# A transformer layer on one core: products in pairs, another order of tasks, and half of the keys' transfers issued by ScalarE

## The chip, the core and the metric

The kernel runs on one core of a Trainium2 chip. The core has TensorE (PE) for matmuls, VectorE (DVE), ScalarE (ACT) and GpSimd (POOL) for elementwise work, and SyncE (SP), which here only issues transfers. The metric is the device time of one execution in microseconds (us), as the median of several runs. Shares and timelines come from one profiled execution.

## The reference

One pre-norm layer over 16 batches of 512 rows with 256 columns: latent attention with 8 heads, then a feed-forward block with ternary weights.

```python
c_q = h_t @ W_DQ + b_DQ
c_kv = h_t @ W_DKV + b_DKV
...
k_r = h_t @ W_KR + b_KR          # one for all heads
q = concatenate([q_c, q_r]); k = concatenate([k_c, k_r])
attn = softmax(q @ k.T / sqrt(160))
o = attn @ v_c
x = x + (o @ W_O + b_O)          # attention over layernorm(x)
...
h = relu(layernorm(x) @ Wq1.T + b1)   # Wq: rounded to -1, 0, 1
x = x + (h @ Wq2.T + b2)
```

## The kernel before

The batches go through a pipeline of 20 steps, s = -2 to 17. In step s the kernel computes the scores, exponentials and output of attention for batch s, prepares the keys of batch s+2, takes the row maxima of batch s+1, and does the feed-forward block of batches s-1 and s-2. Steps 2 to 13 are a hardware loop of two steps, run six times; the others are written out.

A step has 32 slots. Slots 0 to 15 are the first group of four heads (gr 0), 16 to 31 the second; within a group four slots each belong to one block of 128 keys (kt 0 to 3). In each slot TensorE does one matmul of scores into bST (L898) and one of score maxima into bMX (L910), which runs LEAD slots ahead. ScalarE takes the exponential of bST into E (L542), and VectorE the maximum of bMX (L694). Both have two banks, so TensorE waits for an eviction two slots back. POOL adds blocks of E into esum (L469) for the softmax sums.

Further work is hung into the slots by tables. TASKS_A holds the preparation: X0 and X1 transpose the normalised input (L934), K makes the latent vectors (L939), G0, G1 and GB the queries' weights times the latents, for the first four heads, the last four, and a bias row (L945, L946), V the values (L949), R the maxima as rows (L953). All of them go through the one bank bGA: each waits until ScalarE, and for K and the G tasks then VectorE, has read it (ga_free). TASKS_F holds the output projection O0 and O1 (L968), the transposes T0 and T1 (L974), the hidden layer H0 to H7 (L980, L981) and the result Y0 to Y3 (L989, L990), all through the one bank bGF. VectorE's places are in V_AT: (slot, 0) is ahead of that slot's maximum, (slot, 1) behind it. S_AT and G_AT do the same for ScalarE (the normalisations "ln", "ln2") and POOL ("pow" is the reciprocal root for ln, "pow2" for ln2; H4 and so on make the low part hl at L449).

The sums of a group (L872, L874: eight matmuls of 32 columns, two passes each) and the products E times V (L883: four matmuls of 32 columns for each kt) are TensorE's narrow work. The products are spread, one every fourth slot. After the sums VectorE transposes them ("LT"), takes reciprocals ("rec"), transposes back ("back") and multiplies the output ("un").

When G0 or G1 has been read into gst as a high and a low part, SyncE copies it to the key tensor KS in twelve transfers of 64 KB (L371), and a thirteenth brings the rows of GB by way of a scratch tensor in memory (L375). The maxima of that group wait for all thirteen (ks_in), and the next use of gst does too. In the step before the first scores (s = -1), the other weights are prepared between the slots (other_weights), the feed-forward ones among them: magnitudes summed, scaled, clipped, rounded, transposed.

Of the kernel before, what the change touches and what calls it, by code (L numbers as in the profile page):

```python
# [11 lines left out]
P = 128  # L12
# [12 lines left out]
V_AT = {"LT1": (1, 0), "rec1": (1, 1), "H4": (2, 0), "back1": (2, 0), "un1": (2, 1), "G1": (3, 0),  # L25
# [36 lines left out]
def layer_kernel(nc, x, W_DQ, b_DQ, W_UQ, b_UQ, W_DKV, b_DKV, W_UK, b_UK, W_UV, b_UV, W_QR, b_QR, W_KR, b_KR,  # L62
# [22 lines left out]
    with ctx:  # L85
# [14 lines left out]
        ones32 = sb("ones32", [P, 32])  # L100
        neghalf = sb("neghalf", [P, NT])
# [44 lines left out]
        ob = sb("ob", [P, 2, D])  # L146
# [21 lines left out]
        gcol = X0f[:, 922:924]
        grec = X0f[:, 924:926]
        negmagic = X0f[:, 926:927]  # L170
        X1f = x2[1][:, :, :].rearrange("p t d -> p (t d)")
        wqr = X1f[0:DC, 0:256]
        bot = X1f[:, 256:512]
        brow = X1f[0:H, 512:896].rearrange("h (k p) -> h k p", k=3)
        b1row = X1f[0:H, 896:1024]
        wabs = hid[:, :, :].rearrange("p f s -> p (f s)")
        onehot = un[0:H, :, :].rearrange("k g s -> k (g s)").rearrange("k (h p) -> k h p", h=H)

# [152 lines left out]
        def _(sp):  # L331
# [51 lines left out]
            def step(st):  # L383
# [13 lines left out]
                if st.ffn:  # L397
                    send(st, 0)
                    send(st, 1)
# [620 lines left out]
```

## Time and profile before

| | |
|---|---|
| three timed runs, us | 1063.87, 1065.94, 1066.99 |
| profiled execution: its time, its span, us | 1064.33, 1062.1 |
| busy, share of span | PE 89%, DVE 67%, POOL 55%, ACT 51% |
| TensorE clock granted | 0.979 on average |
| DMA, mean over the span | 56 GB/s |

The span goes from the first to the last instruction. A share is an average over the whole span: TensorE's ends are modelled and overlap, so that the distance from one start to the next tells more than the busy time. In a timeline row the columns are start, duration, engine, line, operation, output and inputs, shapes, and the number of pieces put together; a bracket at the end gives the idle time of the engine ahead of it and what ended it.

### The profile page before, as it was taken

Reading aid. Unit: us, or ns where it says so; the run is one execution under the profiler, and the core shown is the slowest. Engines: PE = TensorE matmul, PEld = TensorE weight load, DVE = VectorE, ACT = ScalarE, POOL = GpSimd, SP = SyncE. Lnnn points to the kernel's source line nnn. Section 1 sums busy time; section 2 is a strip of 40 time slices with the busy share of each in tenths; the row PEclk is TensorE's granted clock in tenths of the full one; section 3 lists DMA queues with packets and bytes.
Section 4 is the critical chain, followed back from the end, with each engine's and each line's share of the span. In section 5 each row is a group of like instructions: output and inputs, shape, how many; then the busy total and the mean of one; then the engine's idle time right before and its main releaser. Section 6 shows DMA issues by size and latency. Waiting matters only on the chain.

```text
span 1062.1 us, 17255 instructions
## 1 busy us (share of the span) xinstructions
PE 943.7 (89%) x5034; PEld 566.4 (53%) x5034; DVE 714.9 (67%) x1361; ACT 545.7 (51%) x966; POOL 587.2 (55%) x450
## 2 busy tenths in 40 slices
PE   4487899899999989899998989999998989999897
PEld 2154344565656555465555555565655646564566
DVE  2366658767677676867677676767777676764364
ACT  2234446555555555646465555555465555646432
POOL 1003535737486674737576573747576473759550
PEclk9988989999999999999999999999999999999998
DMA  7212212112021213112131312202121311110100
GB/s 180 74 43 63 72 38 72 39 44 77 25 78 48 81 38 86 44 34 76 28 82 43 86 38 66 64 25 77 37 82 38 91 38 46 56 47 2 40 14 27
DMA packets 51927, 59.39 MB, mean 56 GB/s; under 512 B 9920, under 2 KB 37376, under 8 KB 51808
## 3 DMA queue, kind: packets, MB, share of 16 engines
q1 hardware_dynamic: 51872, 58.80, 20.4%
q14 instruction: 39, 0.32, 0.1%
q8 instruction: 16, 0.26, 0.1%
HBM read 21.28 MB, written 8.91 MB: 28 GB/s over the span
## 4 chain that ended last, share of the span: by engine, by line
PE 66%; DVE 16%; issue 6%; ACT 5%; SPq 2%; DMA 2%; POOL 1%; DVEq 0%; ACTq 0%; POOLq 0%
PE bMX L910 9%; PE bST L898 9%; PE bU L883 9%; PE bGF L989 5%; PE bGF L990 5%; PE bGF L980 4%; DVE shift L694 4%; PE bGF L981 3%; PE bL L872 3%; PE bGA L939 3%; PE bL L874 3%; PE bGF L968 3%; DVE hh L781 2%; SPq L371 2%; ACT xln L547 2%
## 5 line engine op out<-in xcount | busy, mean ns | idle before, releaser
L694 DVE TENSOR_REDUCE shift<-bMX 128x1 fp32r<-128x512 f32 x512 | 346.9, 687 | 179.1 <-PE bMX L910 176.0
L542 ACT ACTIVATE E<-bST 128x512 f32<-128x512 f32 x512 | 295.5, 595 | 282.5 <-PE bST L898 271.2
L910 PE MATMUL bMX<-KS,CQX 98*128 98x512 f32 x512 | 232.0, 457 | 35.9 <-DVE shift L694 21.2
L469 POOL TENSOR_TENSOR esum<-E 128x512 f32<-128x512 f32 x128 | 162.9, 1285 | 129.3 <-ACT E L542 127.6
L898 PE MATMUL bST<-CQS,KS 106*128 106x512 f32 x512 | 229.3, 450 | 0.0
L898 PEld LDWEIGHTS bST<-CQS,KS 106*128 106x128 f32 x512 | 97.5, 191 | 147.8 <-issue 70.5
L469 POOL TENSOR_TENSOR esum<-esum,E 128x512 f32<-128x512 f32 x128 | 163.5, 1289 | 22.5 <-ACT E L542 22.5
L449 POOL TENSOR_TENSOR hl<-hid,hh 128x512 fp32r<-128x512 f32 x116 | 152.9, 1328 | 22.3 <-DVE hh L781 22.3
L910 PEld LDWEIGHTS bMX<-KS,CQX 98*128 98x128 f32 x512 | 100.1, 197 | 85.8 <-DVE shift L694 50.6
L472 POOL TENSOR_TENSOR x<-x,b2row 128x1024 f32<-128x1024 f32 x16 | 38.3, 2395 | 191.4 <-ACT yln L555 191.4
L883 PE MATMUL bU<-E,V 128*32 128x512 f32 x1024 | 139.8, 618 | 0.0
L989 PE MATMUL bGF<-w2T,hh 128*128 128x256 f32 x464 | 116.4, 288 | 6.5 <-POOL hl L449 3.3
L612 ACT ACTIVATE hid<-bGF,b1col 128x512 f32<-128x512 f32 x119 | 81.9, 689 | 72.9 <-PE bGF L981 72.8
L990 PE MATMUL bGF<-w2T,hl 128*128 128x256 f32 x464 | 115.9, 287 | 0.0
L781 DVE CAST hh<-hid 128x512 fp32r<-128x512 f32 x128 | 99.5, 777 | 15.0 <-ACT hid L612 15.0
L980 PE MATMUL bGF<-yh,w1T 128*128 128x512 f32 x238 | 98.2, 413 | 12.0 <-DVE yl L778 10.4
L989 PEld LDWEIGHTS bGF<-w2T,hh 128*128 128x128 f32 x464 | 90.4, 195 | 9.3 <-issue 7.7
L981 PE MATMUL bGF<-yl,w1T 128*128 128x512 f32 x238 | 93.9, 395 | 0.0
L990 PEld LDWEIGHTS bGF<-w2T,hl 128*128 128x128 f32 x464 | 90.6, 195 | 2.3
L738 DVE STREAM_TRANSPOSE un<-bL 128x512 f32<-128x512 f32 x32 | 23.0, 718 | 60.6 <-PE bL L874 60.6
L980 PEld LDWEIGHTS bGF<-yh,w1T 128*128 128x128 f32 x238 | 44.9, 189 | 34.8 <-DVE yl L778 14.4
L968 PE MATMUL bGF<-M,un 128*128 128x256 f32 x248 | 59.6, 383 | 1.9 <-DVE un L748 1.6
(157 smaller groups left out, 1076.3 us busy)
## 6 DMA issues: line engine op xcount, KB each, us to landing
KS<-gst SPq DMA_DIRECT2D x384, 64.0 KB
xln<-in_L_attn_h_t SPq DMA_DIRECT2D x16, 512.0 KB, 4.2
x<-in_L_attn_h_t SPq DMA_DIRECT2D x16, 512.0 KB, 3.7
out<-ob SPq DMA_DIRECT2D x64, 128.0 KB, 1.7
CQS<-CQX SPq DMA_DIRECT2D x16, 192.0 KB, 2.5
E<-in_L_ffn_W SPq DMA_DIRECT2D x2, 1024.0 KB, 6.0
E<-in_L_attn_W_O SPq DMA_DIRECT2D x1, 1024.0 KB
gscr<-grow SPq DMA_DIRECT2D x16, 32.0 KB
```

Of the source, the lines that this page charges most:

```text
L449: g.tensor_tensor(hl[:, f, :], hid[:, f % 4, :], hh[:, f, :], ALU.subtract).then_inc(hl_done, 1)
L469: g.tensor_tensor(esum[:, j, :], first, E[:, kt, j, :], ALU.add).then_inc(es_done, 1)
L542: a.activation(E[:, kt, j, :], ST[n % 2][:, :], ACT.Exp, scale=SCALE).then_inc(e_done, 1)
L694: v.reduce_max(shift[p][:, t, KM + head:KM + head + 1], MX[m % 2][:, :], AX.X).then_inc(mx_done, 1)
L781: v.tensor_copy(hh[:, i, :], hid[:, i % 4, :]).then_inc(hh_done, 1)
L883: last = mm(U[j * DC:(j + 1) * DC, :], V[p][:, kt, :], E[:, kt, j, :], start=(kt == 0), stop=(kt == NT - 1))
L898: mm(ST[n % 2][:, :], KS[st.par][:, gr * G + j, kt * P:(kt + 1) * P], CQS[st.par][:, :], start=True, stop=True).then_inc(st_full, 1)
L910: mm(MX[m % 2][:, :], CQX[p][:, t * P:(t + 1) * P], KS[p][0:KM, head, :], start=True, stop=True).then_inc(mx_full, 1)
L980: mm(bk[:, :], w1T[:, k, f], yh[:, k, :], start=(k == 0), stop=False)
L981: last = mm(bk[:, :], w1T[:, k, f], yl[:, k, :], start=False, stop=(k == KD - 1))
L989: mm(bk[:, 0:D], hh[:, f, q], w2T[:, f, :], start=(f == 0), stop=False)
L990: last = mm(bk[:, 0:D], hl[:, f, q], w2T[:, f, :], start=False, stop=(f == NF - 1))
```

## The change

The tables are new (TASKS_A, TASKS_F, V_AT, S_AT, G_AT), and LEAD is 5. The products run in pairs: kt 0 and 1 of a group in its slot 8, kt 2 and 3 right behind the sums of that group, in slot 16 or in slot 0 of the next step. The second matmul of a G task takes all 128 rows, with A2's first 64 rows set to zero once. GB comes ahead of G0. Of the twelve transfers of a group SyncE issues six and ScalarE six, three each in slots 2 and 4 (G1) and 18 and 19 (G0). ScalarE waits for VectorE's half of the G task ahead of each three. The addition of battn on POOL moves from slot 29 to slot 1 of the next step. The result has four staging tiles in place of two. The feed-forward weights are loaded in s = -1 into hid, yln and x2 and prepared in s = 0 (inner_weights): ScalarE sums their magnitudes in slots 0 and 2, VectorE scales and clips them in slots 6 to 13, and TensorE and ScalarE turn them in slots 14 to 29; what remains in s = -1 is called output_weights.

On VectorE the statistics of ln2 stood at (12, 1) before, ahead of K's halves at (14, 0), and Y0's eviction at (13, 1).

The core of the diff:

```diff
-TASKS_A = {1: "G1", 3: "V", 9: "X0", 11: "X1", 13: "K", 16: "G0", 18: "GB", 30: "R"}
-TASKS_F = {0: "H4", 2: "H5", 4: "H6", 6: "H7", 8: "O0", 10: "O1", 12: "Y0", 14: "Y1", 16: "Y2", 18: "Y3",
-           20: "T0", 22: "T1", 24: "H0", 26: "H1", 28: "H2", 30: "H3"}
-LEAD = 4
+TASKS_A = {1: "G1", 4: "V", 8: "X0", 10: "X1", 12: "K", 14: "GB", 16: "G0", 29: "R"}
+TASKS_F = {2: "H4", 4: "H5", 6: "H6", 8: "H7", 10: "O0", 12: "O1", 14: "Y0", 17: "Y1", 18: "Y2", 20: "Y3",
+           21: "T0", 22: "T1", 23: "H0", 25: "H1", 27: "H2", 29: "H3"}
+LEAD = 5
...
+        "O0": (11, 0), "K": (13, 0), "O1": (13, 0), "ln2 stats": (13, 1), "Y0": (15, 0), "GB": (15, 0),
+        "ln2 nmr": (16, 0), "LT0": (16, 1), "rec0": (16, 1), "back0": (16, 1), "G0": (17, 0), "un0": (17, 0),
...
+KEYS_AT = (("G1", 1, 2, 2), ("G1", 1, 3, 4), ("G0", 0, 2, 18), ("G0", 0, 3, 19))
...
             def keys(p, gr):
-                for j in range(G):
+
+                for j in range(2):
...
                     p = 1 - st.par
 
                     sp.wait_ge(ga_free, a_index(st, "G1") + 1)
-                    sp.dma_start(CQS[p][0:3 * DC, :].bitcast(F32), CQX[p][0:3 * DC, :].bitcast(F32)).then_inc(cqs_in, 16)
-                    sp.wait_ge(g_sent, (s + 2) * 16)
                     key_rows(p, 1)
                     keys(p, 1)
-                if st.ffn:
-                    send(st, 0)
-                    send(st, 1)
-                if st.a:
-
-                    sp.wait_ge(ga_free, a_index(st, "G0") + 1)
-                    keys(st.par, 0)
-                if st.ffn:
-                    send(st, 2)
+                    sp.dma_start(CQS[p][0:3 * DC, :].bitcast(F32), CQX[p][0:3 * DC, :].bitcast(F32)).then_inc(cqs_in, 16)
+                if not st.full and s == -1:
+                    at = loads(w_f)
+                    at(w1n.rearrange("p (n d) -> p n d", n=NF), W1.rearrange("(n p) d -> p n d", p=P))
+                    for i in range(KD):
+                        at(w2n[i], W2[i * P:(i + 1) * P, :])
                 if st.a:
                     made, read = a_index(st, "GB") + 1, (s + 1) * N_KS * 16
                     sp.wait_ge(ga_free, made)
                     wait(sp, ks_in[1], read)
                     sp.dma_start(gscr[st.par].rearrange("a h s -> h a s"), grow[:, :, :].bitcast(F32)).then_inc(g_sent, 16)
                 if st.ffn:
-                    send(st, 3)
+                    send(st, 0)
+                if st.a:
+
+                    sp.wait_ge(ga_free, a_index(st, "G0") + 1)
+                    keys(st.par, 0)
+                    sp.wait_ge(g_sent, (s + 3) * 16)
+                    key_rows(st.par, 0)
+                if st.ffn:
+                    for t in range(1, NT):
+                        send(st, t)
                 if st.sm:
-                    if not st.full and s == 0:
-                        sp.wait_ge(su_act, 12)
-                        sp.wait_ge(su_dve, 7)
-                        sp.wait_ge(su_pe, 12)
-                        sp.wait_ge(aw_done, 1)
+                    if not st.full and s == 1:
+                        sp.wait_ge(turn_done, 8)
                     if st.ffn:
                         sp.wait_ge(y_free, (s - 2) * NT + NT)
                     sp.dma_start(x2[st.par][:, :, :],
                                  x[bass.ds(s, 1)].rearrange("a (t p) d -> p (a t) d", p=P)).then_inc(xr_in, 16)
-                if st.a:
-                    sp.wait_ge(g_sent, (s + 3) * 16)
-                    key_rows(st.par, 0)
...
+                    if st.out and n == G_AT["battn"]:
+                        pool.wait_ge(xr_in, s * 16)
+                        g.tensor_tensor(x2[1 - st.par][:, :, :], x2[1 - st.par][:, :, :],
+                                        battn[:, None, :].broadcast_to([P, NT, D]), ALU.add).then_inc(xb_done, 1)
...
+                    for task, p, j, at in KEYS_AT:
+                        if n == at and st.has_a(task):
+                            keys(st, task, st.par if p == 0 else 1 - st.par, j)
...
+
+            def keys(st, task, p, j):
+                gr = int(task[1])
+                act.wait_ge(ga_free, a_index(st, task) + 1)
+                for k in range(3):
+                    act.dma_start(KS[p][k * DC:(k + 1) * DC, gr * G + j, :].bitcast(F32),
+                                  gst[j * DC:(j + 1) * DC, k % 2, :].bitcast(F32)).then_inc(ks_in[gr], 16)
...
+            def inner_weights(n):
+
                 if n == 0:
+                    act.wait_ge(w_f, 16 * N_F)
+                    a.activation(hh[:, 0:4, :].rearrange("p f s -> p (f s)"), w1n, ACT.Abs,
+                                 accum_out=gsum[:, 0:1]).then_inc(abs_done, 1)
+                if n == 2:
+                    a.activation(hh[:, 4:6, :].rearrange("p f s -> p (f s)"), w2n[0], ACT.Abs,
+                                 accum_out=gsum[:, 1:2]).then_inc(abs_done, 1)
+                    a.activation(hh[:, 6:8, :].rearrange("p f s -> p (f s)"), w2n[1], ACT.Abs,
+                                 accum_out=wsum[:, 7:8]).then_inc(abs_done, 1)
...
                     if n == 0 and st.out:
                         sums(s - 1, 1)
+                        product(s - 1, 1 - st.par, 1, 2)
+                        product(s - 1, 1 - st.par, 1, 3)
                     if n == 16 and st.sm:
                         sums(s, 0)
-                    if n == 1 and st.out:
-                        product(s - 1, 1 - st.par, 1, NT - 1)
-                    if n >= 5 and n % 4 == 1 and st.sm:
-                        product(s, st.par, (n - 5) // 16, (n - 5) // 4 % NT)
+                        product(s, st.par, 0, 2)
+                        product(s, st.par, 0, 3)
+                    if n in (8, 24) and st.sm:
+                        product(s, st.par, n // 16, 0)
+                        product(s, st.par, n // 16, 1)
                     if not st.full and s == -1:
-                        other_weights(n)
...
-                    last = mm(GA[:, :], A2[W:2 * W, c:c + P], T2[W:2 * W, :], start=False, stop=True)
+                    last = mm(GA[:, :], A2[:, c:c + P], T2[:, :], start=False, stop=True)
```

The order on TensorE around the first group's sums (slot 16). Before, from bL (the sums) on; bU is the product, bST the scores, bMX the maxima:

```order
688 L872 MATMUL bL<-esum,ones 32x512 x4
689 L874 MATMUL bL<-E,ones 32x512 x4
690 L898 MATMUL bST<-CQS,KS 128x512
691 L256 REGISTER_ALU
692 L910 MATMUL bMX<-KS,CQX 128x512
693 L879 REGISTER_ALU
694 L883 MATMUL bU<-E,V 32x512 x4
695 L898 MATMUL bST<-CQS,KS 128x512
```

And in the changed kernel:

```order
665 L907 MATMUL bL<-esum,ones 32x512 x4
666 L909 MATMUL bL<-E,ones 32x512 x4
667 L914 REGISTER_ALU
668 L918 MATMUL bU<-E,V 32x512 x4
669 L914 REGISTER_ALU
670 L918 MATMUL bU<-E,V 32x512 x4
671 L933 MATMUL bST<-CQS,KS 128x512
```

Before, two wide matmuls stood between the sums and one product (kt 3, in slot 17); now the products of kt 2 and kt 3 stand directly behind the sums.

The order on ScalarE in slots 0 to 6 of step 14, before (E is an exponential, gst G1's high part, hid a piece of the hidden layer):

```order
348 L542 ACTIVATE E<-bST 128x512
349 L600 ACTIVATE gst<-bGA,bG 128x512
350 L542 ACTIVATE E<-bST 128x512
351 L612 ACTIVATE hid<-bGF,b1col 128x512
352 L542 ACTIVATE E<-bST 128x512
353 L583 ACTIVATE V<-bGA 128x128
354 L542 ACTIVATE E<-bST 128x512
355 L612 ACTIVATE hid<-bGF,b1col 128x512
```

And in the changed kernel, where the DMA rows are the transfers:

```order
383 L550 ACTIVATE E<-bST 128x512 x2
384 L620 ACTIVATE gst<-bGA,bG 128x512
385 L550 ACTIVATE E<-bST 128x512
386 L632 ACTIVATE hid<-bGF,b1col 128x512
387 L587 DMA KS<-gst 32x512 x3
388 L550 ACTIVATE E<-bST 128x512 x2
389 L603 ACTIVATE V<-bGA 128x128
390 L632 ACTIVATE hid<-bGF,b1col 128x512
391 L587 DMA KS<-gst 32x512 x3
392 L550 ACTIVATE E<-bST 128x512 x2
```

Three transfers now stand between H4's eviction in slot 2 and the exponential of slot 3, and three more ahead of that of slot 5.

The order on VectorE from K's halves (T, CQX) on, before:

```order
318 L754 SCALAR_TENSOR_TENSOR T<-bGA,bkc,T 64x512
319 L756 SCALAR_TENSOR_TENSOR CQX<-bGA,bkc,CQX 32x512
320 L693 REGISTER_ALU
321 L694 TENSOR_REDUCE shift<-bMX 128x1
322 L786 REGISTER_ALU
323 L790 TENSOR_TENSOR ob<-bGF,x_1 128x256
324 L693 REGISTER_ALU
325 L694 TENSOR_REDUCE shift<-bMX 128x1
326 L682 SCALAR_TENSOR_TENSOR nmr<-mv,rstd 128x4
```

And in the changed kernel, first from K's halves to the statistics of ln2:

```order
299 L784 SCALAR_TENSOR_TENSOR T<-bGA,bkc,T 64x512
300 L786 SCALAR_TENSOR_TENSOR CQX<-bGA,bkc,CQX 32x512
301 L802 REGISTER_ALU
302 L805 TENSOR_TENSOR x_0<-bGF,x_0 128x512
303 L721 REGISTER_ALU
304 L722 TENSOR_REDUCE shift<-bMX 128x1
305 L752 REGISTER_ALU
306 L696 BN_STATS stats<-x_0 128x6 x4
```

then from their end to GB's half (grow):

```order
309 L706 TENSOR_SCALAR vareps<-mv 128x4
310 L721 REGISTER_ALU
311 L722 TENSOR_REDUCE shift<-bMX 128x1
312 L816 REGISTER_ALU
313 L819 REGISTER_ALU
314 L820 TENSOR_TENSOR ob<-bGF,x_1 128x256
315 L790 ISA
316 L791 SCALAR_TENSOR_TENSOR grow<-bGA,gb,grow 8x512
```

O1's eviction (x_0) and the statistics have moved behind K's halves, and GB's half stands behind Y0's eviction (ob).

## Rows read from the trace of the kernel before

**Rows 1.** The page's part on the chain that ended last, by engine.

```profile
PE 66%; DVE 16%; issue 6%; ACT 5%; SPq 2%; DMA 2%; POOL 1%; DVEq 0%; ACTq 0%; POOLq 0%
```

**Rows 2.** Timeline of ScalarE: evictions of task R, three of sixteen.

```profile
86.41 0.59 ACT L588 ACTIVATE CQS<-bGA 10x512 fp32r<-10x512 f32 x1 [2.03 <-PE bGA L953]
...
549.95 0.59 ACT L588 ACTIVATE CQS<-bGA 10x512 fp32r<-10x512 f32 x1
...
610.26 0.59 ACT L588 ACTIVATE CQS<-bGA 10x512 fp32r<-10x512 f32 x1
```

**Rows 3.** Timeline of TensorE, slots 0 to 2: start, duration, line.

```profile
552.73 1.07 PE L872 MATMUL bL<-esum,ones 128*32 128x512 f32 x8
553.62 1.04 PE L874 MATMUL bL<-E,ones 128*32 128x512 f32 x8
554.59 0.50 PE L898 MATMUL bST<-CQS,KS 106*128 106x512 f32 x1
554.92 0.39 PE L945 MATMUL bGA<-T,A 128*128 128x512 f32 x1
555.24 0.49 PE L946 MATMUL bGA<-T,A 64*128 64x512 f32 x1
555.66 0.50 PE L910 MATMUL bMX<-KS,CQX 98*128 98x512 f32 x1
556.10 1.06 PE L883 MATMUL bU<-E,V 128*32 128x512 f32 x8
557.09 0.50 PE L898 MATMUL bST<-CQS,KS 106*128 106x512 f32 x1
557.43 0.40 PE L910 MATMUL bMX<-KS,CQX 98*128 98x512 f32 x1
557.66 0.40 PE L980 MATMUL bGF<-yh,w1T 128*128 128x512 f32 x1
```

**Rows 4.** Timeline of TensorE: X0 in slot 9 of the same step.

```profile
571.13 0.66 PE L934 MATMUL bGA<-ident,xln 128*128 128x128 f32 x4 [0.96 <-ACT xln L547]
```

**Rows 5.** Timeline of SyncE's queue: one group's transfers of keys.

```profile
560.92 7.48 SPq L371 DMA_DIRECT2D KS<-gst  x12
```

**Rows 6.** Timeline of VectorE, the same step.

```profile
559.07 0.74 DVE L766 SCALAR_TENSOR_TENSOR gst<-bGA,bG,gst 128x512 fp32r<-128x512 f32 x1
...
567.58 0.91 DVE L682 SCALAR_TENSOR_TENSOR nmr<-mv,rstd 128x4 f32<-128x4 f32 x1
...
577.57 1.40 DVE L668 BATCH_NORM_STATS2 stats<-x 128x6 f32<-128x256 f32 x4
...
582.86 0.74 DVE L756 SCALAR_TENSOR_TENSOR CQX<-bGA,bkc,CQX 32x512 fp32r<-32x512 f32 x1
...
585.55 0.15 DVE L682 SCALAR_TENSOR_TENSOR nmr<-mv,rstd 128x4 f32<-128x4 f32 x1
```

**Rows 7.** Timeline of POOL, the same step, around pow.

```profile
564.81 1.29 POOL L449 TENSOR_TENSOR hl<-hid,hh 128x512 fp32r<-128x512 f32 x1
566.21 1.02 POOL L456 TENSOR_TENSOR rstd<-vareps,neghalf 128x4 f32<-128x4 f32 x1
567.20 2.50 POOL L469 TENSOR_TENSOR esum<-E 128x512 f32<-128x512 f32 x2
```

**Rows 8.** Timeline of ScalarE: the normalisation of the input.

```profile
568.52 1.09 ACT L547 ACTIVATE xln<-xln,nmr,rstd 128x256 f32<-128x256 f32 x2 [1.74 <-DVE nmr L682]
...
570.00 1.08 ACT L547 ACTIVATE xln<-xln,nmr,rstd 128x256 f32<-128x256 f32 x2
```

**Rows 9.** Timeline of TensorE: K.

```profile
578.76 1.88 PE L939 MATMUL bGA<-xT,wk 128*128 128x512 f32 x4
```

**Rows 10.** Chain of waits in order of time: T1 and H0 (start, us, what).

```profile
599.48 0.45 PE bGF L974 x4
...
601.43 0.47 PE bGF L980
```

**Rows 11.** Timeline of TensorE: the first maxima, in s = -2.

```profile
39.65 1.22 PE L910 MATMUL bMX<-KS,CQX 98*128 98x512 f32 x2 [10.17 <-DMA KS<-gscr]
```

More of the change, by code:

```diff
@@ L168, in layer_kernel @@
[L168 to L176, printed above, removed]
+        wo = Ef[:, 0:2048].rearrange("p (h n) -> p h n", h=H)
+        wuq = Ef[0:DC, 2048:3072]
+        wuk = Ef[0:DC, 3072:4096]
@@ L177, in layer_kernel @@
+        brow = Ef[0:H, 7200:7584].rearrange("h (k p) -> h k p", k=3)
+        b1row = Ef[0:H, 7584:7712]
         onehot = un[0:H, :, :].rearrange("k g s -> k (g s)").rearrange("k (h p) -> k h p", h=H)
+        w1n = hid[:, :, :].rearrange("p f s -> p (f s)")
+        w2n = [w[:, :, :].rearrange("p t d -> p (t d)") for w in (yln, x2[1])]
+        gsum, gcol, grec, negmagic = wsum[:, 0:2], wsum[:, 2:4], wsum[:, 4:6], wsum[:, 6:7]
         tq = bank[0][:, 0:H * DC].rearrange("p (h c) -> p h c", h=H)
@@ L249, in layer_kernel @@
         hl_late = sem("hl_late")
-        o_sent = [sem(f"o_sent{i}") for i in range(2)]
+        o_sent = [sem(f"o_sent{t}") for t in range(4)]
         def wait(eng, s, value):
@@ L443, in _ @@
                 g.memset(shift[i][:, :, 3 * DC:KM].bitcast(F32), 1.0).then_inc(cst, 1)
-            pool.wait_ge(cst, 6)
+            pool.wait_ge(cst, 5)
+            for t in range(NT):
+                pool.wait_ge(o_sent[t], 16)
+            g.memset(wsum[:, 7:8], 0.0).then_inc(cst, 1)
             def lower(st, f):
@@ L567, in step @@
                     if not st.full and s == -1:
-                        other_weights(n)
+                        output_weights(n)
+                    if not st.full and s == 0:
+                        inner_weights(n)
+            def keys(st, task, p, j):
[4 more added lines that the diff above has]
+                                  gst[j * DC:(j + 1) * DC, k % 2, :].bitcast(F32)).then_inc(ks_in[gr], 16)
             def act_a_task(st, task, n):
@@ L699, in step @@
                     if not st.full and s == -1:
-                        other_weights(n)
+                        output_weights(n)
+                    if not st.full and s == 0:
+                        inner_weights(n)
             def dve_task(st, task):
@@ L859, in other_weights, with inner_weights @@
-                if n == 20:
-                    mm(L[:, 0:D], ones128, bsum, start=True, stop=True).then_inc(su_pe, 1)
+                    last.then_inc(m_full, 1)
+                if n == 12:
+                    pe.wait_ge(m_done, 1)
+                    mm(L[:, 0:D], ones128[:, :], bsum, start=True, stop=True).then_inc(ba_full, 1)
                 if n == 31:
-                    pe.wait_ge(su_act, 12)
-                    pe.wait_ge(su_dve, 7)
+                    pe.wait_ge(ba_done, 1)
                     pe.wait_ge(mask_in, 16 * 2 * NT)
+            def inner_weights(n):
+                if n == 5:
+                    pe.wait_ge(abs_done, 3)
+                    pe.wait_ge(b1_done, 1)
+                    mm(GF[:, 0:2], ones128[:, :], gsum, start=True, stop=False)
+                    mm(GF[:, 1:2], ones128[:, :], wsum[:, 7:8], start=False, stop=True).then_inc(gsum_full, 1)
+                i = n // 2 - 7
+                if n % 2 == 0 and 0 <= i < 8:
+                    pe.wait_ge(clip_done, 2 if i < 4 else 6)
+                    wait(pe, turn_done, i)
+                    for j in range(4):
+                        if i < 4:
+                            n1 = (i % 2) * 4 + j
+                            src = w1n[:, n1 * D + (i // 2) * P:n1 * D + (i // 2 + 1) * P]
+                        else:
+                            n2 = 2 * (i - 4) + j // 2
+                            src = w2n[j % 2][:, n2 * P:(n2 + 1) * P]
+                        last = tr(GF[:, j * P:(j + 1) * P], src, ident[:, :])
+                    last.then_inc(turn_full, 1)
+                if n == 31:
+                    pe.wait_ge(turn_done, 8)
```

221 lines of the change are left out of this document (101 added, 120 removed), and 8 rows, old and new, of the table V_AT.

## The prediction, as put on record

> **What bounds the kernel now.** I read the chain of waits first: TensorE carries 66% of it, VectorE 16% [rows 1]. Then I looked for the repeating unit. The R task's eviction comes once a step; 549.95 and 610.26 are one step apart, 60.31 us, and the loop holds twelve of them; the first R stands at 86.41, so the start-up is 86 us [rows 2]. Then the TensorE timeline of a step, for what a narrow group costs [rows 3] and where TensorE stands still [rows 4]; last the timelines of the engines that it waits for [rows 5 to 9]. The reader should see two kinds of loss: a price for each change between 32-column and 128-column matmuls, and waits for chains that run over three engines.
>
> **Removed on TensorE.** In [rows 3] plain 512-column matmuls start 0.23 us apart (557.43 to 557.66). One product takes 0.99 (556.10 to 557.09) and the matmul behind it 0.34; entering costs another 0.1. The sums' first eight passes, followed by more narrow ones, take 0.89 (552.73 to 553.62), the last eight 0.97. So a product that directly follows narrow work costs 0.89, alone 0.99 + 0.1 + 0.1 = 1.19: 0.3 saved. Before there were ten narrow groups a step, now four: 6 x 0.3 = 1.8 us. The G tasks' second matmul had 64 rows: starts 554.59, 554.92, 555.24, 555.66 are 0.33, 0.32, 0.42 apart, and the next entry is late too. With 128 rows I expect plain 0.23: about 0.35 saved x 3 = 1.0 us. Together 2.8 us of a step. If the drain is no cost of the switch, nothing; if the entry to a following group counts, 3.2. I take 2.8, since these are start-to-start distances.
>
> The Trainium skill's "TensorEngine Tiling (Array Packing)", section on tiling modes, says that a change of mode drains TensorE. The trace agrees in the 0.89 against 0.99. By that rule alone the step would fall by the whole 2.8, which is the second rival.
>
> **First part of a step, from the end of the sums to X0.** Before, it lasts from 554.59 to 571.13, 16.5 us [rows 3, 4]. TensorE ends it with a wait for ScalarE. In the new order O0, H7, one slot's matmuls and one product leave this part, but the chain of the other engines decides:
> - VectorE had G1's second half done at 559.81, 5.2 us after the sums [rows 6]. The new order has the same work ahead of it (LT, rec, back, one maximum, un, G1): 5.2.
> - Now ScalarE waits for this in slot 2, with the exponentials of slots 3 and 4 queued behind, and issues three transfers. Twelve took SyncE 7.48 us, 0.62 each [rows 5]; ScalarE's own price is not in the trace. Bounds: 0 (hidden under an evaluation that runs) and 1.24 each (both queues' issues in each other's way). I take SyncE's 0.62, the only row of this transfer: 1.9, to 7.1. Two exponentials follow, about 0.5 each: 8.2.
> - POOL's first sum of E needs slot 4's exponential, 1.3; behind it stands hl, 1.29 [rows 7], to 10.7; only then the power, 1.02: 11.75.
> - nmr on VectorE ended in the old step when POOL's following sum ended: it took 0.91 beside a sum, 0.15 when POOL was idle [rows 6, 7]. So another 1.3 is possible: 13.0.
> - The first pair of ln evictions to the end of the second was 2.6 (568.52 to 571.08) [rows 8]; hid of H6 now stands between, 0.6. X0 at 16.3.
> If the issues cost nothing and the rest is as said, the two exponentials are done by 6, POOL comes to the power at 8.7 and X0 starts at 14.3. I take the middle, 15.3: the second burst (slot 4) can lie under evaluations already handed over, and the first only in part. TensorE has 9 to 10 us of work there, so it waits about 6.
>
> The skill's "SBUF — State Buffer", on VectorE beside GpSimd, says that a VectorE instruction with two SBUF inputs and a GpSimd instruction exclude each other. The 0.91 against 0.15 agrees. Without this rule X0 comes 1.3 earlier; nothing above needs it.
>
> **Rest of a step.** Before 60.3 - 16.5 = 43.8 us. To it come O0 (1.7) and one slot's pair (0.5), while H7 comes and H4 goes: +2.2. It loses one product's worth by pairs (-1.1), the sums' tail (-0.3), two G's (-0.8) and its old waits (-1.2, at T0 and H0). That is 42.6 of work. New waits:
> - GB at slot 14 behind K at slot 12. K started at 578.76 and VectorE's last half ended at 583.60, 4.85 later [rows 6, 9]. TensorE now has K and its maximum (1.95), O1 (1.7) and three plain matmuls, 4.4: waits 0.5.
> - G0 behind GB. VectorE now does, after K's halves: O1 (0.67), a maximum (0.6), ln2 stats (1.40 and 0.5 of small ones) [rows 6], another maximum, Y0 (0.34), then GB's half (0.73): K + 9.9, while TensorE is at K + 8.2. Wait 1.75; 0 if part of it slips in earlier. I take the half, 0.9.
> - T0, T1, H0 in slots 21, 22, 23. T1's start to H0's start was 1.95, by eviction and yl [rows 10]. Between them TensorE now has the transposes and one slot, 0.9: 1.05 twice, 2.1.
> Sum 42.6 + 0.5 + 0.9 + 2.1 = 46.1. The step: 15.3 + 46.1 = 61.4, against 60.3: +1.1, in 12 steps +13.
> Here ScalarE's bursts in slots 18 and 19 lie beside Y1, Y2 and Y3 (2.4 us of TensorE's work a slot) and cost nothing; with double price they push T0's eviction by some 0.5.
>
> **The ends.** In s=-2 the first maximum started at 39.65 after a wait of 10.17 for keys [rows 11]. Half of 12 issues go to ScalarE, so SyncE is done 6 x 0.62 = 3.7 earlier, less about 1 for GB first: -2.7. The step s=-1 loses the FFN weights' VectorE passes, transposes and sums of magnitudes. I estimate -6 from that, with bounds 0 and -9. They return in s=0, whose F slots are empty, but two magnitude passes stand between its first exponentials: +5. The four partial steps (1, 14, 15 and 0) take shares of the change: +2. Ends: -2.
>
> **Sum** against the profiled execution (span 1062.1, its own time 1064.3): 1064.3 + 13 - 2 = 1075.3. The three timed runs have a median 1.6 above it, so 1077. Two values above are middles between ends far apart (X0, G0). With both dear ends the step is 16.3 + 46.9 = 63.2, +35 in 12 steps, and the time 1064.3 + 35 - 2 + 1.6 = 1099; with both cheap ends 14.3 + 45.2 = 59.5, 1055. SyncE's price of an issue is the nearest row and speaks for the dear side, so I put the forecast a little above the sum, at 1080.
>
> **Rivals.**
> 1. The chains hold less than I think: transfers issue for nothing on ScalarE (X0 at 14.3) and G0 and GB don't wait. Step 14.3 + 44.7 = 59.0: -16, with the ends -2: 1048. For it: ScalarE idles almost half the time. Against: three issues stand in front of an exponential that TensorE needs two slots later.
> 2. TensorE's saving comes out whole, with waits as before: -2.8 x 12 = -34, some -6 in the partial steps, -2: 1024. For it: 66% of the chain is TensorE's. Against: the waits' ends are set by VectorE and ScalarE, and filler moved away from them.
> 3. Slower still: the issues of the two queues slow each other, 1.24 each. Slots 2 and 4 cost 1.9 more, slots 18 to 21 0.5: step 63.8, +42 - 2: 1106. It decides as soon as ScalarE's issue in the timeline is longer than SyncE's 0.62. The skill's "DMA: Bandwidth & Descriptors", on issuing engines not being separate DMA queues, says that issuing from several engines saves only the sequencer's time. If the generator is what takes 0.62, the rule points to this rival; no row shows two queues at once.
> 4. All cancels: step 60.3 to 60.5: 1066.
>
> **Chances.** Forecast 0.46, with its own range 1070 to 1100; rival 1 0.22; rival 2 0.12; rival 3 0.12; rival 4 0.08. What the measurement can tell from no change is 0.3%, 3 us. Faster 0.22 + 0.12 = 0.34, same 0.08, slower 0.46 + 0.12 = 0.58. The range holds all but the far half of rivals 2 and 3: 1036 to 1106.
>
> **What would show it.** Right: a step of 61 to 63 us; pairs of products in 1.88 us; X0 15 to 16 us after the sums with TensorE waiting 5 us or more for ln evictions; G0 waiting for GB's VectorE half; H0 and T1 each waiting 1 us; ScalarE's transfers at 0.6 with a late exponential behind those of slot 2. Wrong: X0's wait under 3 us; issues under 0.2; or a second product in a pair that takes 0.99.

## The result, and the profile after

The changed kernel takes 1183.76 us, the median of four runs (1180.31 to 1185.99); the kernel before took 1064.9 beside it. The ratio is 1.111, 95% interval 1.108 to 1.115: 119 us slower. The forecast was 1080 with a range of 1036 to 1106. The sign was right; the size was not, and the range did not hold it. The profiled execution spans 1182.0 us against 1062.1.

The page after, its parts on TensorE's clock and on the chain, and one of its groups (group, count, busy us and mean ns, idle time before):

```profile
PEclk9967977899998989899998989899898989999999
...
PE 54%; DVE 15%; issue 11%; ACT 11%; POOL 4%; ACTq 3%; DMA 0%; SPq 0%; DVEq 0%; POOLq 0%
...
L811 DVE CAST hh<-hid 128x512 fp32r<-128x512 f32 x128 | 114.5, 894 | 96.3 <-ACT hid L632 95.8
```

In [rows 1] TensorE holds 66% of the chain, now 54%; waiting ("issue") and ScalarE have doubled. The PEclk digits, tenths of the full clock in forty slices, alternate between 9 and 8 in much of the loop. In the kernel before the loop ran at the full clock. The forecast had left this out; it is a part of the loss and not the whole, as the experiments show. Windows of the twelve loop steps, before and after (from:to, length, busy times of PE, PEld, DVE, ACT, POOL, then the mean granted clock of TensorE, DMA share and GB/s):

```profile
187.50:911.95 724.45, 672.73 (x3673) 406.11 (x3673) 523.81 (x996) 398.85 (x709) 450.32 (x337) 1.00 0.20 56
```

```profile
200.11:1021.45 821.34, 699.54 (x3672) 434.09 (x3671) 551.29 (x997) 395.50 (x709) 451.30 (x337) 0.94 0.18 49
```

The same 3,670 matmuls, 60.4 us a step before and 68.4 after: +96.9 of the 119.9 us. The evictions of R, which answer to [rows 2]:

```profile
76.47 0.59 ACT L608 ACTIVATE CQS<-bGA 10x512 fp32r<-10x512 f32 x1 [10.13 <-PE bGA L993]
135.00 0.59 ACT L608 ACTIVATE CQS<-bGA 10x512 fp32r<-10x512 f32 x1
200.11 0.59 ACT L608 ACTIVATE CQS<-bGA 10x512 fp32r<-10x512 f32 x1
...
611.88 0.59 ACT L608 ACTIVATE CQS<-bGA 10x512 fp32r<-10x512 f32 x1
679.55 0.59 ACT L608 ACTIVATE CQS<-bGA 10x512 fp32r<-10x512 f32 x1
```

Before, they stood at 86.41, 136.25 and 187.50. So the start-up to the first R is 9.9 us shorter, the next two steps (s = 0 and 1) are 8.7 and 13.9 longer, the loop 96.9, and what lies behind it 10.4.

**Waits in one step.** TensorE's rows in the step from 611.88 that waited over 0.3 us for another engine:

```profile
615.81 0.50 PE L945 MATMUL bMX<-KS,CQX 98*128 98x512 f32 x1 [0.91 <-DVE shift L722]
625.58 0.50 PE L933 MATMUL bST<-CQS,KS 106*128 106x512 f32 x1 [0.52 <-ACT E L550]
628.11 0.79 PE L945 MATMUL bMX<-KS,CQX 98*128 98x512 f32 x1 [1.55 <-DVE shift L722]
634.32 0.86 PE L974 MATMUL bGA<-ident,xln 128*128 128x128 f32 x4 [2.67 <-ACT xln L555]
648.31 0.50 PE L985 MATMUL bGA<-T,A 128*128 128x512 f32 x1 [0.35 <-DVE CQX L786]
653.17 0.50 PE L985 MATMUL bGA<-T,A 128*128 128x512 f32 x1 [1.25 <-DVE grow L791]
668.43 0.66 PE L1014 MATMUL bGF<-ident,yln 128*128 128x128 f32 x4 [0.94 <-DVE yl L808]
670.59 0.47 PE L1020 MATMUL bGF<-yh,w1T 128*128 128x512 f32 x1 [1.03 <-DVE yl L808]
```

Their sum is 9.2 us. In the step of [rows 4] five rows waited so long: X0's 0.96, H0's 0.57 and these three, together 4.1:

```profile
559.86 0.62 PE L949 MATMUL bGA<-selc,T 128*128 128x32 f32 x4 [0.89 <-DVE gst L766]
566.77 0.50 PE L910 MATMUL bMX<-KS,CQX 98*128 98x512 f32 x1 [1.05 <-DVE shift L694]
596.68 0.66 PE L974 MATMUL bGF<-ident,yln 128*128 128x128 f32 x4 [0.64 <-DVE ob L790]
```

**The clock in the same step** (windows of the changed kernel):

```profile
623.90:627.90 4.00, 2.15 (x8) 1.08 (x7) 3.92 (x13) 2.29 (x5) 1.73 (x2) 0.99 0.73 177
627.90:630.90 3.00, 2.79 (x7) 2.21 (x8) 2.69 (x4) 0.63 (x2) 3.00 (x3) 0.50 0.32 92
634.00:638.00 4.00, 3.68 (x13) 2.19 (x17) 1.10 (x2) 1.91 (x4) 3.42 (x3) 0.58 0.00 0
```

TensorE was busy 2.15 of 4 us, and then got half its clock, 1.2 of 2.4 GHz, for 3 us of work; it stood for X0, and again the 4 us behind the wait ran mostly at the lower level. A wait can thus be paid twice: as it passes, and in the work behind it. The second payment is not always due. X0 comes 16.3 to 16.4 us behind the sums in eleven of the twelve loop steps (16.9 in the first), although their clock differs, since X0 waits for the chain of the other engines anyway: a slower stretch ahead of it only shortens its wait. The loop's mean of 0.94 is 0.06 x 2 = 12% of 821 us at the lower level, 99 us. That bounds the price of the clock at half of it, 49 us; e1 below gives a closer estimate of some 33.

### The profile page after: what moved, and what is told of

It reads as the page before. It is cut to its first block, busy times and chain, and to the rows that moved or that the text cites. A ratio compares the mean times of both kernels' runs of the same rounds, so it can differ in the third digit from the quotient of the medians.

```text
span 1182.0 us, 17257 instructions
## 1 busy us (share of the span) xinstructions
PE 976.6 (83%) x5036; PEld 603.3 (51%) x5036; DVE 744.1 (63%) x1363; ACT 539.9 (46%) x968; POOL 588.8 (50%) x452
## 4 chain that ended last, share of the span: by engine, by line
PE 54%; DVE 15%; issue 11%; ACT 11%; POOL 4%; ACTq 3%; DMA 0%; SPq 0%; DVEq 0%; POOLq 0%
PE bU L918 10%; PE bMX L945 6%; PE bST L933 5%; PE bGF L1029 4%; DVE shift L722 4%; PE bGF L1030 4%; PE bGF L1020 4%; PE bGF L1021 3%; PE bL L907 3%; PE bL L909 3%; ACTq L587 3%; ACT hid L632 3%; ACT E L550 2%; PE bGA L979 2%; PE bGF L1008 2%
## 5 line engine op out<-in xcount | busy, mean ns | idle before, releaser
L550 ACT ACTIVATE E<-bST 128x512 f32<-128x512 f32 x512 | 290.2, 595 | 368.1 <-PE bST L933 315.9
L945 PE MATMUL bMX<-KS,CQX 98*128 98x512 f32 x512 | 242.0, 478 | 49.4 <-DVE shift L722 40.3
L811 DVE CAST hh<-hid 128x512 fp32r<-128x512 f32 x128 | 114.5, 894 | 96.3 <-ACT hid L632 95.8
L945 PEld LDWEIGHTS bMX<-KS,CQX 98*128 98x128 f32 x512 | 106.8, 209 | 97.5 <-DVE shift L722 73.6
L1020 PE MATMUL bGF<-yh,w1T 128*128 128x512 f32 x238 | 108.4, 456 | 18.6 <-DVE yl L808 17.0
L1021 PE MATMUL bGF<-yl,w1T 128*128 128x512 f32 x238 | 105.3, 442 | 0.0
L918 PEld LDWEIGHTS bU<-E,V 128*32 128x32 f32 x1024 | 32.5, 120 | 86.5 <-issue 83.8
L1020 PEld LDWEIGHTS bGF<-yh,w1T 128*128 128x128 f32 x238 | 50.4, 212 | 41.2 <-DVE yl L808 21.7
L974 PE MATMUL bGA<-ident,xln 128*128 128x128 f32 x128 | 25.0, 328 | 46.5 <-ACT xln L555 45.8
L820 DVE TENSOR_TENSOR ob<-bGF,x 128x256 f32<-128x256 f32 x58 | 24.5, 423 | 59.5 <-PE bGF L1030 59.5
```

The lines of the kernel that those rows point to most:

```text
L550: a.activation(E[:, kt, j, :], ST[n % 2][:, :], ACT.Exp, scale=SCALE).then_inc(e_done, 1)
L918: last = mm(U[j * DC:(j + 1) * DC, :], V[p][:, kt, :], E[:, kt, j, :], start=(kt == 0), stop=(kt == NT - 1))
L945: mm(MX[m % 2][:, :], CQX[p][:, t * P:(t + 1) * P], KS[p][0:KM, head, :], start=True, stop=True).then_inc(mx_full, 1)
L1020: mm(bk[:, :], w1T[:, k, f], yh[:, k, :], start=(k == 0), stop=False)
L1021: last = mm(bk[:, :], w1T[:, k, f], yl[:, k, :], start=False, stop=(k == KD - 1))
```

## The experiments

All ratios are to the kernel before, timed beside each. Steps are means over the loop's twelve, from R to R (before 60.37, changed 68.45).

**e1: the changed kernel, all key transfers on SyncE.**

```
 keys of SyncE:  for j in range(2):  ->  for j in range(G):
 KEYS_AT = (...)                     ->  KEYS_AT = ()
```

> The changed kernel with all twelve transfers of a group issued by SyncE again; all else as changed. Theory W (the waits that the new tables make carry the loss, and the issues on ScalarE are only a part of it): the first part of a step, 16.3 us from the sums' end to X0, shortens by 1 to 2 us, the step goes from 68.4 to 66 to 67.5, the time to 1150 to 1170. Theory T (the issues on ScalarE are the main cause): the step falls to 61 to 62 us, the time to under 1100. Theory K (SyncE's six were on the keys' path, and now twelve are): no faster than 1184.

1166.3 us, ratio 1.099 (1.094 to 1.103): theory W. ScalarE's half of the issues costs 17.5 of the 119 us. The start-up loses most of what it had won (first R at 84.27). What remains, over 100 us, lies elsewhere. One step (331.38 to 395.68) ran at the full clock and took 64.3 us, the step from 527.31 to 595.61 at 0.90 took 68.3: with the same order of work, 4 us go with the clock. Two steps cut at the sums' end and at X0 show where (windows; first the two parts at the full clock, then the same parts in the slower step):

```profile
337.47:351.99 14.52, 9.93 (x53) 6.16 (x46) 11.93 (x26) 8.40 (x17) 8.88 (x8) 1.00 0.25 62
351.99:401.24 49.25, 44.46 (x258) 28.48 (x262) 31.41 (x58) 24.26 (x43) 27.52 (x22) 1.00 0.17 51
```

```profile
534.45:549.08 14.63, 11.06 (x54) 6.82 (x46) 11.92 (x26) 8.40 (x17) 8.30 (x8) 0.85 0.25 61
549.08:602.77 53.69, 48.92 (x257) 29.90 (x261) 31.07 (x58) 24.24 (x43) 29.09 (x22) 0.91 0.16 47
```

The first part takes the same time at either clock, and X0's wait in it shrinks from 2.81 to 1.80; the rest is 4.4 us longer at the lower one. In the changed kernel the rest lasts 50.8 to 53.0 us, 52.0 on average. Held against the 49.25 here, its clock costs about 2.75 us a step, 33 us of the loop's 97. This is an estimate across two kernels; e5's steps at the full clock, in which ScalarE issues as in the changed kernel, have the same 49.2.

**e2: the kernel before with paired products only.**

```
 n == 0:   sums(s-1, 1); product(.., 1, 2); product(.., 1, 3)
 n == 16:  sums(s, 0);   product(.., 0, 2); product(.., 0, 3)
 n in (9, 25): product(.., n // 16, 0); product(.., n // 16, 1)
```

> The kernel before with products in pairs alone: kt 0 and 1 in slot 9 of a group, kt 2 and 3 right behind the sums; old tables, old transfers. From the rows a product behind narrow work costs 0.89 instead of 1.19: six fewer changes, 1.8 us a step, 14 steps: 1065 - 25 = 1040 if TensorE's work is what bounds. If the chains of the other engines bound most of the step, the gain is under 0.5 us a step: 1058 to 1065. If moving filler away uncovers waits, slower than 1065.

1110.25 us, ratio 1.047 (1.040 to 1.054): the edit that was to save 1.8 us a step loses 45 us. It is the third outcome of the expectation, in which moved filler uncovers waits. Two steps of this one execution (windows):

```profile
321.44:384.23 62.79, 54.97 (x307) 34.67 (x307) 43.48 (x84) 32.55 (x59) 37.55 (x29) 1.00 0.20 55
255.41:321.44 66.03, 58.20 (x307) 36.15 (x307) 44.25 (x84) 32.56 (x60) 37.68 (x29) 0.95 0.19 53
```

Even at the full clock the step is 62.8, 2.4 longer than before, 29 us over twelve steps; the mean of the twelve is 63.8, so the lower clock adds about 12. At the full clock TensorE is 1.1 us less busy than in a step before (672.73 / 12 = 56.06 against 54.97), so a saving is there, if under the 1.8 us written; busy time is modelled, so the size is rough. The waits of the step from 447.92 (timeline of TensorE):

```profile
459.23 0.62 PE L952 MATMUL bGA<-selc,T 128*128 128x32 f32 x4 [2.05 <-DVE gst L766]
463.44 0.50 PE L910 MATMUL bMX<-KS,CQX 98*128 98x512 f32 x1 [1.15 <-DVE shift L694]
466.15 0.50 PE L910 MATMUL bMX<-KS,CQX 98*128 98x512 f32 x1 [1.05 <-DVE shift L694]
470.52 0.66 PE L937 MATMUL bGA<-ident,xln 128*128 128x128 f32 x4 [0.97 <-ACT xln L547]
```

V waits 2.05 instead of 0.89, since VectorE's G1 half stands behind un, and un behind the pair at the sums; a second maximum waits 1.05 in the stretch from which a product was taken. With the later rows of the step (0.65, 0.82, 0.49, 0.47) it is 7.7 us against 4.1.

**e3: the kernel before with 128-row G matmuls only.**

```
 mm(GA, A2[W:2*W, c:c+P], T2[W:2*W, :], ..)  ->  mm(GA, A2[:, c:c+P], T2[:, :], ..)
 + memset(A2[0:W, :], 0.0), once
```

> The kernel before with only the G tasks' second matmul over 128 rows. From the rows 1.0 us a step saved on TensorE: 1065 - 14 = 1051 if TensorE's work bounds there; 1060 to 1065 if G tasks are followed by waits that take it up.

1047.34 us, ratio 0.985 (0.983 to 0.988). This part of the change is a gain of 17.6 us: 1.2 a step, 14 in the loop, and most of the rest ahead of the first R.

**e4: the kernel before with half of the key transfers on ScalarE** (three in each of slots 3, 5, 18, 19).

> The kernel before with half of the keys' transfers on ScalarE alone, three each in slots 3, 5, 18 and 19. Theory W: 0.62 us each in front of an exponential, seen as a wait of TensorE for it in slots 4 to 7; 1 to 2 us a step: 1080 to 1095. Theory T: 4 us a step or more: 1120 and above. If the issues lie under running evaluations: 1062 to 1068.

1079.93 us, ratio 1.014 (1.011 to 1.017), +15 us. By its time this is theory W, but not by its sign: in the step from 495.51 no matmul waits over 0.25 us for an exponential, and X0 waits 2.88 instead of 0.96. Seven of the twelve steps are 61.4, at the full clock. The others are 62.9 to 64.2, four of them at 0.95 to 0.97 and one (62.9) at 1.00. In that one VectorE was busy 2.5 us longer; why, the rows read here don't show.

**e5: the changed kernel with extra matmuls in its stalls.**

```
 + slots 6 and 7, once GA is free: 4 x mm(GA, A1[:, H:H+P], T2)   (not read)
 + ahead of X0's wait:             8 x the same
```

> The changed kernel with sixteen extra 512-column matmuls in each of the twelve loop steps, written into GA where nobody reads them: four in slot 6, four in slot 7, eight just ahead of X0's wait for ScalarE (in the changed kernel this wait is 2.67 us, and the clock stands at 0.50 to 0.68 of full in the four us before X0 and the three behind it). Theory A (the loss runs through the clock: stalls let it fall to the 1.2 GHz level, and the matmuls behind the stall then take 0.43 instead of 0.23): stretches at the lower level shrink from 188 us to under 100, the mean clock rises from 0.92 to 0.96 or more, and the time falls by 25 to 50 us, to about 1145. Theory B (the waits are the loss, the clock only follows them): the clock may rise, but the time stays at 1175 to 1200, since 16 x 0.23 = 3.7 us of matmuls a step are added beside waits of other engines.

1176.21 us, ratio 1.106 (1.103 to 1.109), 7.6 us less than the changed kernel, with intervals that overlap (1.108 to 1.115). The time lies in theory B's range, at its lower end; theory A's 1145 missed by 31 us. The loop's clock rose only from 0.94 to 0.97, so the run doesn't test what a loop at the full clock would take. Three of its loop steps kept the full clock; they took 65.6 to 65.7 us, the others 67 to 69. That is still 5.3 us a step over the kernel before, and the part up to X0 is 16.4, as without the fill, so most of the loss stands at the full clock too. The fill doesn't reach the stalls in slots 3 to 5 and those for T1 and H0.

**e6: the changed kernel with spread products.** The product calls as before (slots 5, 9, ... and 1), all else as changed.

> The changed kernel with its products spread again as before the change (one at slots 5, 9, 13, ... and 1), tables and transfers as changed. Pairs in the old kernel cost 45 us. Theory A (pairs are the largest single cause here too: two bursts of 3.6 us and the missing filler in slots 5 and 13): the time falls by 40 to 65 us, to 1120 to 1145, and the step from 68.5 to 64.5. Theory B (the new slots of tasks are the cause; with them there is no filler to lose): it falls by less than 20, to 1165 or more.

1133.44 us, ratio 1.065 (1.063 to 1.068). Theory A by its time: the pairs cost 50 us here. The step is 65.4, not the 64.5 that it gave.

**e7: the kernel before with pairs that don't touch the sums.**

```
 n == 1:               products 2, 3 of the group before
 n == 9, 25:           products 0, 1        n == 17:  products 2, 3
```

> The kernel before with its products in pairs, but neither pair joined to the sums: products 0 and 1 in slots 9 and 25, products 2 and 3 one slot behind the sums (17 and 1). Pairs joined to the sums cost 45 us. Theory A (the burst of 3.6 us of narrow matmuls, in which neither ST nor MX is fed, is the cause): without it the pairs cost under 15 us, 1050 to 1080, and the clock returns to 0.975. Theory B (what is lost is the filler in slots 5, 13, 21, 29, where TensorE now stands waiting for the other engines): the time stays at 1095 to 1115.

1088.36 us, ratio 1.023 (1.021 to 1.025). Between the two theories: of the 45 us, 22 go with the joining to the sums and 23 stay with the pairing. The waits agree: in the step from 438.67, at the full clock, V waits 0.89 again, as before the change, while the two maxima still wait 1.15 and 1.05; the sum is 6.3 us, between e2's 7.7 and the 4.1 before. At the full clock its step is 61.9, at 0.95 it is 63.4.

**e8: the kernel before with the changed kernel's other parts:** 128-row G matmuls, output tile of four, inner weights in s = 0. Old tables, spread products, SyncE for all keys.

> The kernel before (its tables, spread products, all key transfers from SyncE) with the changed kernel's other parts: 128-row G matmuls, the inner weights moved from step -1 to step 0, output tile of four. The 128 rows alone gave 1047. The changed kernel's first R eviction stood 10 us earlier than before, its steps 0 and 1 took 22 us longer than before, some 16 of that by what each loop step lost too. Theory A (the move of the weights is a net gain): 1035 to 1045. Theory B (the weights only move, and step 0 pays for them): 1046 to 1056.

1044.4 us, ratio 0.982 (0.980 to 0.984), the best of all kernels here, 20 us under the kernel before. The move of the weights brings 3 us over e3, with intervals that overlap (0.9795 to 0.9841 and 0.9828 to 0.9876): theory A, by its number, but weakly, and a gain that is not shown. Its step is 59.2.

**e9: e6 with the extra matmuls of e5.** Spread products leave one stall at X0 (3.98 us), into which the sixteen fit.

> The changed kernel with spread products (1133.4 us, one stretch of 3.6 us at the 1.2 GHz level in each step, right behind X0's wait of 3.98 us) and the sixteen extra 512-column matmuls of the filled kernel (four in slots 6 and 7, eight ahead of X0's wait), which here fit into that wait. Theory A (the stretch at the lower level is caused by the standstill and costs 1.8 us a step): the loop's steps stay at a granted clock of 1.00 and last 63 to 63.8 instead of 65.2; the time is 1105 to 1118. Theory B (the clock follows something else, or costs nothing because waits absorb it): 1128 to 1145.

1111.02 us, ratio 1.044 (1.042 to 1.046): 22.4 us faster than e6, with 192 more matmuls of 512 columns. The loops of e6 and of e9 (windows):

```profile
193.91:978.85 784.94, 688.71 (x3674) 421.55 (x3673) 550.15 (x996) 398.62 (x708) 451.63 (x337) 0.97 0.19 52
```

```profile
191.70:956.56 764.86, 707.61 (x3867) 444.71 (x3866) 558.46 (x997) 399.50 (x709) 453.79 (x338) 1.00 0.19 53
```

Theory A: the clock went to 1.00 and 20 us of the loop went, by matmuls that compute nothing. The Trainium skill's "TensorE: Matmul & The Clock Gate", in its terms, puts the penalty at the throttled time times one minus the ratio, here a half. The trace agrees in size: e6's 0.97 makes some 6% of its 785 us at the lower level, 47 us, and half of that is 24, an estimate by that page; the filled loop won 20, with 3.7 us of matmuls a step to place.

**e10: the new slots.** e6 with all key transfers on SyncE. Besides the new tables this keeps LEAD at 5, the new order on VectorE and on SyncE, GB ahead of G0 and battn in slot 1.

> The changed kernel with spread products and all twelve key transfers on SyncE: of the change only the new slots, the 128-row G matmuls and the start-up's other order are left. ScalarE's issues cost 15 to 17.5 us with the old kernel and with the pairs. Theory A (they delay X0 by the same amount here, and with it comes a stretch at the lower clock): X0's wait falls from 3.98 to 2.5 or less, the time to 1105 to 1120. Theory B (in the new slots X0 is set by VectorE and POOL, and the issues are hidden): 1128 to 1136.

1103.79 us, ratio 1.038 (1.035 to 1.042): 29.6 us less than e6, more than theory A's 13 to 28. X0's wait fell to 2.81, not to the 2.5 that it gave. Two steps of it:

```profile
320.13:384.98 64.85, 57.95 (x307) 35.60 (x307) 43.94 (x85) 33.14 (x60) 37.40 (x29) 0.95 0.19 53
638.64:700.69 62.05, 55.17 (x307) 34.18 (x307) 44.27 (x85) 33.14 (x60) 37.42 (x29) 1.00 0.20 55
```

Same work, 2.8 us of PE busy time and 2.8 us of step apart. At the full clock the step is 62.05 against e8's 59.2. The waits from one end of the sums to the next say where (timeline of TensorE; a step at the full clock has the same waits within 0.02):

```profile
527.68 0.50 PE L945 MATMUL bMX<-KS,CQX 98*128 98x512 f32 x1 [0.93 <-DVE shift L722]
532.63 0.66 PE L971 MATMUL bGA<-ident,xln 128*128 128x128 f32 x4 [2.81 <-ACT xln L555]
550.62 0.50 PE L982 MATMUL bGA<-T,A 128*128 128x512 f32 x1 [0.69 <-DVE grow L791]
558.75 0.39 PE L1026 MATMUL bGF<-w2T,hh 128*128 128x256 f32 x1 [1.07 <-DVE ob L820]
568.56 0.47 PE L1017 MATMUL bGF<-yh,w1T 128*128 128x512 f32 x1 [1.03 <-DVE yl L808]
579.99 0.50 PE L945 MATMUL bMX<-KS,CQX 98*128 98x512 f32 x1 [0.29 <-DVE shift L722]
```

6.8 us against 4.1 in e8: the difference of 2.7 is nearly that of the steps at the full clock, 2.9. X0 waits 1.9 more, G0 0.7 behind GB, Y2 1.1 for Y1's eviction one slot ahead of it, H0 0.5 more; V's wait (0.85) and T0's (0.64) are gone.

This step and the next show that a wait alone does not decide the clock. X0 waited 2.8 us in both, and TensorE had been busy 1.2 of the four us ahead of it in both. Behind X0 the clock was different (windows):

```profile
532.50:536.50 4.00, 3.87 (x15) 2.38 (x19) 1.53 (x4) 2.33 (x5) 3.23 (x4) 0.64 0.00 0
596.10:600.10 4.00, 3.95 (x25) 2.46 (x25) 2.13 (x4) 2.45 (x5) 3.86 (x4) 1.00 0.00 0
```

**The account.** Each line adds one part to the one above it:

| kernel | us | step | the part costs, us |
| --- | --- | --- | --- |
| before | 1064.9 | 60.4 | |
| + 128-row G (e3) | 1047.3 | 59.2 | -17.6 |
| + weights and output tile (e8) | 1044.4 | 59.2 | -2.9 |
| + new slots (e10) | 1103.8 | 63.5 | +59.4 |
| + issues by ScalarE (e6) | 1133.4 | 65.4 | +29.6 |
| + pairs (the change) | 1183.8 | 68.4 | +50.4 |

The prices depend on the order: ScalarE's issues cost 15 on the kernel before, 17.5 on top of the pairs and 29.6 without them. A part of this is the clock. On top of the pairs they lengthen the part up to X0 by 1.8 us a step (14.5 to 16.3), 22 in the loop, but seven of e1's loop steps ran at 0.90, while all of the changed kernel's but the first ran at 0.92 to 0.95.

The largest line, the new slots, is a bundle. Of its 59.4 us the loop holds 52: some 34 at the full clock (62.05 against 59.2), the rest with the lower clock. No run separates the tables from LEAD 5, from GB's place or from the order on SyncE; the waits above say which tasks wait, not which of these edits makes them wait.

## Why the prediction was wrong, by its own steps

**The saving on TensorE.** G's 128 rows were put at 1.0 us a step and measured 1.2 (e3). The price of a pair was right too: 1.83 us, against 1.88 written. The step that failed is to book the pairs' 1.8 us as a gain. A product that is taken out of slot 5 or 13 was cover for VectorE's and ScalarE's chains, and one that is put behind the sums is a delay of the ST and MX matmuls that feed them. Measured in its place: +45 us on the kernel before, +50 on the changed one. The argument was there, in one half sentence against rival 2 (the waits' ends are set by others, and filler moved away from them), and it was not given a price.

**The clock.** No step of the prediction read TensorE's clock; every duration was taken from a loop at 1.00, as if each wait cost only its own length. e9 shows 22 us for curing one stall a step, and in the changed kernel some 33 us of the loop, by the estimate from e1, at most 49, hang on it. It is not the larger part: at the full clock the step would still be about 65.6 (16.35 to X0 and 49.25 behind it, and e5's full-clock steps took that), where 61.4 was written and 63.2 with both dear ends.

**First part, sums to X0.** The chain was right item by item within 0.3 us, and ended at its dear end, the larger of the two bounds. (Written out, its items give 10.8 and 11.8 where 10.7 and 11.75 stand; the end, 16.3, is right.) The pair that marks the sums' end, VectorE's G1 half, ScalarE's burst, the exponentials behind it, POOL and VectorE (timelines of the changed kernel; compare [rows 5 to 8]):

```profile
617.98 1.90 PE L918 MATMUL bU<-E,V 128*32 128x512 f32 x16
622.24 0.74 DVE L796 SCALAR_TENSOR_TENSOR gst<-bGA,bG,gst 128x512 fp32r<-128x512 f32 x1
623.02 1.80 ACTq L587 DMA_DIRECT2D KS<-gst  x3
624.93 1.08 ACT L550 ACTIVATE E<-bST 128x512 f32<-128x512 f32 x2 [1.70 <-issue]
626.28 1.19 DVE L706 TENSOR_SCALAR vareps<-mv 128x4 f32<-128x4 f32 x1
627.40 1.27 POOL L455 TENSOR_TENSOR hl<-hid,hh 128x512 fp32r<-128x512 f32 x1
628.62 1.20 POOL L466 TENSOR_TENSOR rstd<-vareps,neghalf 128x4 f32<-128x4 f32 x1
629.86 1.24 DVE L710 SCALAR_TENSOR_TENSOR nmr<-mv,rstd 128x4 f32<-128x4 f32 x1 [0.31 <-POOL rstd L466]
631.13 1.09 ACT L555 ACTIVATE xln<-xln,nmr,rstd 128x256 f32<-128x256 f32 x2 [2.60 <-DVE nmr L710]
```

The sums' end is 617.98 and X0 634.32, 16.3 apart; the dear end was 16.3, and 15.3 was taken. The first exponential stands 1.70 behind the issues; nmr takes 1.24 beside POOL's sum, as computed. Without the issues it is 14.5 (e1) and, without the pairs too, 13.9 (e10, 518.8 to 532.63): the cheap end, 14.3, was right for that case. To take the middle was the fault: the trace had nothing that hid the first burst.

**G0's wait** again: VectorE's GB half ended 9.8 behind K (K at 643.41, G0 at 653.17), the dear K + 9.9, and TensorE waited 1.25. "I take the half, 0.9" missed by 0.35. GB's wait was 0.35 (0.5 written), T1 and H0 1.97 (2.1 written): right.

**The rest of the step,** from X0 to the next sums' end, is the largest term that missed: 52.0 us on average (50.8 to 53.0) against 46.1 written. About 2.75 of the 5.9 go with the clock. At the full clock it is 49.25, in e1 as in e5, and 3.15 stay. Of these 1.1 are waits (4.6 against 3.5 written): G0's, and above all those for maxima at the step's end that I had not seen, such as the 0.91 at 615.81. There the tail of the step has a hand: POOL runs late with its sums and hl, and VectorE's casts of hh stretch beside it (timeline of VectorE):

```profile
608.25 1.58 DVE L811 CAST hh<-hid 128x512 fp32r<-128x512 f32 x1 [1.06 <-ACT hid L632]
...
610.96 1.54 DVE L811 CAST hh<-hid 128x512 fp32r<-128x512 f32 x1
```

The cast's mean over the kernel is 894 ns, 818 in e10 and 777 before. Another 1.0 is work that moved over X0. The prediction wrote +2.2 for O0 and one slot. From e8 to e10, at the full clock and without waits, the part ahead of X0 loses 3.2 us (13.3 to 10.1) and the rest gains 3.3 (41.8 to 45.1). For the last us the rows read here show no single place; that stays open.

**The ends.** They were put at -2 in all and came to +23. The first R came 9.9 us earlier, against 8.7 written, but this agreement is luck: the split of the issues brought 7.8 (84.27 in e1 to 76.47) where 2.7 was written, and the moved weights 2.3 (83.33 in e3 to 81.02 in e8) where 6 was. The return of the weights in s = 0 costs 3.2 by the same two runs (48.34 to 51.50), 5 written; the changed kernel's step s = 0 is 8.7 longer, so it pays more than that. The partial steps, put at +2 in all, cost far more: s = 1 alone is 13.9 longer, at a clock of 0.79, and what lies behind the loop 10.4.

**The rivals.** Rivals 1, 2 and 4 needed waits no longer than before, and fell with 9.2 against 4.1 us. Rival 3 fell by its own condition: ScalarE's issue took 0.60 (1.80 for three), while SyncE issued beside it. By the Trainium skill's "DMA: Bandwidth & Descriptors", on issuing engines not being separate DMA queues, several issuers save only the sequencer's time; the row of 1.80 us agrees with that and not with the further step that the prediction took from it, a shared generator that would make each issue dearer. So the time that came nearest, 1106, belonged to a mechanism that did not occur. All four shared two assumptions of the forecast, that a product moved away from a wait saves its time and that a matmul costs what it cost before. The upper end of the range was 78 us too low.

## What to carry to other kernels

Before a matmul is moved away from a wait, price it as cover: a group that is cheaper to run in one burst may be worth more where it stood, and what the burst delays is the input of the other engines. In a kernel where TensorE bounds and runs at the full clock, look at the granted clock around each wait that a change adds, and compare the step at both levels: in e6 a wait of 3.98 us cost some 1.7 us more in the matmuls behind it. Split the step where one chain decides; ahead of X0 a lower clock cost nothing here, behind it up to 4.4 us. Between a cheap and a dear end, take the end that names no cover, not the middle.

## What the runs showed of the hardware

- TensorE's granted clock fell where the engine had just been waiting: busy 2.15 of 4 us, it then ran at 0.50 for 3 us. A wait did not always bring this: behind equal waits of 2.8 us the clock was 0.64 in one step and 1.00 in another (e10). Within one execution equal steps took 62.05 us at 1.00 and 64.85 at 0.95 (e10).
- Matmuls whose output nobody reads, put into a stall, made a kernel 22.4 us faster (e9 against e6).
- Two queues that issued transfers at the same time kept their price: three on ScalarE in 1.80 us, and beside them six on SyncE in 3.71:

```profile
623.32 3.71 SPq L374 DMA_DIRECT2D KS<-gst  x6
```

- Padding the G tasks' 64-row matmul, which stands between 128-row ones, to 128 rows was worth 17.6 us in the whole kernel, three such matmuls a step (e3).
